# The opening of a decoder layer: products of ones on TensorE, first rows in two transfers, four small loads issued by ScalarE

## The edit

TensorE runs 16 products of `ones` with itself, 128 by 128, into PSUM bank 5, once `ones` is set; VectorE sets `ones` before `onesrow`. The first sequence's rows come in two transfers of two tiles each, with a semaphore (`x0_rest`) for the second, and VectorE takes the statistics of the first two tiles before it waits for the others. SyncE issues `wx` and `wdt` only; `alog`, `steps`, `bdt` and `dsk` are issued by ScalarE at the head of its program. VectorE limits `alog` behind the norm of its part of the first sequence, not in front of it. `w_in` still counts six loads, and the first small products still wait for all of them.

```diff
--- before.py
+++ after.py
...
             W_IN, KV_IN, LATE_IN = 16 * 6, 16 * 7, 16 * 7
             CHUNKS = [slice(16 * i, 16 * (i + 1)) for i in (0, 2, 1, 3)]
             COPIED = 3
             WHOLE = 2
+            WARM = 16
 
             def first_sync(sp, small_loads, up_load, down_load):
                 def x_load(b):
                     sp.dma_start(X[:, b * TB:(b + 1) * TB, :],
                                  d["x"][b].rearrange("(t p) d -> p t d", p=P)).then_inc(x_in[b], 16)
 
-                x_load(0)
+                for h, sem in enumerate((x_in[0], x0_rest)):
+                    sp.dma_start(X[:, 2 * h:2 * h + 2, :],
+                                 d["x"][0, 2 * h * P:2 * (h + 1) * P].rearrange("(t p) d -> p t d", p=P)).then_inc(sem, 16)
                 for dst, src in ((ident[:], d["ident"]), (small[:], d["small"])):
                     sp.dma_start(dst, src).then_inc(consts_in, 16)
                 for dst, src in ((wx[:], d["W_xT"].rearrange("(k p) r -> p k r", p=P)),
-                                 (wdt[:].rearrange("r e g -> r (e g)"), d["W_dtT"]), (bdt[:], d["b_dt"]),
-                                 (dsk[:], d["D_skip"]), (alog[:], d["A_log"]), (steps[:], d["steps"])):
+                                 (wdt[:].rearrange("r e g -> r (e g)"), d["W_dtT"])):
                     sp.dma_start(dst, src).then_inc(w_in, 16)
                 sp.dma_start(win[:], d["W_inT"].rearrange("(k p) e -> p k e", p=P)).then_inc(win_in, 16)
                 for b in range(1, 3):
@@ -369,8 +371,10 @@
                         if t % 2:
                             last.then_inc(o_psum, 1)
 
+                pe.wait_ge(ones_ready, 1)
+                for _ in range(WARM):
+                    nc.tensor.matmul(PS[:, 5, 0:P], ones[:], ones[:], start=True, stop=True)
                 pe.wait_ge(w_in, W_IN)
-                pe.wait_ge(ones_ready, 1)
                 for k in range(KE):
                     nc.tensor.matmul(PS[0:R, 6, 0:1], wx[:, k, 0:R], ones[:, 0:1],
                                      start=k == 0, stop=k == KE - 1)
@@ -503,12 +507,21 @@
                     dve.wait_ge(g_high, b + 1)
                     low(nc.vector, gl[:, b % SLOTS, :], sz[:, b % SLOTS, :], gh[b % 2][:]).then_inc(g_low, 1)
 
+                nc.vector.memset(ones[:], 1.0).then_inc(ones_ready, 1)
                 nc.vector.memset(onesrow[:], 1.0)
-                nc.vector.memset(ones[:], 1.0).then_inc(ones_ready, 1)
-                stats_part(0)
+                dve.wait_ge(x_in[0], 16)
+                for t in range(2):
+                    nc.vector.bn_stats(stats[:, t, :], X[:, t, :])
+                dve.wait_ge(x0_rest, 16)
+                for t in range(2, TB):
+                    last = nc.vector.bn_stats(stats[:, t, :], X[:, t, :])
+                link(last)
+                for t in range(TB):
+                    last = nc.vector.bn_aggr(mv[:, t, :], stats[:, t, :])
+                last.then_inc(hn_var, 1)
+                apply_part(0)
                 dve.wait_ge(w_in, W_IN)
                 nc.vector.tensor_scalar(alog[:], alog[:], 88.7, None, ALU.min).then_inc(alog_ready, 1)
-                apply_part(0)
                 dve.wait_ge(small_mm, 1)
                 nc.vector.tensor_copy(dlt[:], PS[0:R, 6, 0:1]).then_inc(dlt_ready, 1)
                 link(nc.vector.tensor_copy(bc[:], PS[:, 7, 0:2 * NS]))
@@ -660,6 +673,9 @@
                                          PS[:, 6:8, :].rearrange("p c (g a e) -> p a (c g) e", a=NA, e=NE),
                                          ACT.Copy).then_inc(ksb_ready, 1)
 
+                for dst, src in ((alog[:], d["A_log"]), (steps[:], d["steps"]), (bdt[:], d["b_dt"]),
+                                 (dsk[:], d["D_skip"])):
+                    nc.scalar.dma_start(dst, src).then_inc(w_in, 16)
                 act.wait_ge(alog_ready, 1)
                 nc.scalar.activation(rate[:], alog[:], ACT.Exp).then_inc(alog_exp, 1)
                 act.wait_ge(win_in, 16)
```

More of the change, by code:

```diff
@@ L224, in first_stage @@
              wout_split, g_high, g_low, yD_ready, g_ready, o_psum, x1_ready, k_psum, kT_ready, v_psum, v_ready, vz,
-             k_ready, bv_ready, bo_psum, bo_ready) = phase_sems(ctx, """consts_in w_in win_in kv_in wout_in late_in
+             k_ready, bv_ready, bo_psum, bo_ready, x0_rest) = phase_sems(ctx, """consts_in w_in win_in kv_in wout_in late_in
                 small_mm ones_ready alog_ready alog_exp dlt_ready t_ready t_exp u_ready u_ln rates_ready prod_ready
@@ L228, in first_stage @@
                 z_psum z_copied sz_ready win_split wout_split g_high g_low yD_ready g_ready o_psum x1_ready k_psum
-                kT_ready v_psum v_ready vz k_ready bv_ready bo_psum bo_ready""")
+                kT_ready v_psum v_ready vz k_ready bv_ready bo_psum bo_ready x0_rest""")
             W_IN, KV_IN, LATE_IN = 16 * 6, 16 * 7, 16 * 7
```

## The program it belongs to

```python
x = x + mamba(layernorm(x))        # this stage
x = x + xattn(layernorm(x), ctx)
x = x + moe(layernorm(x))

def mamba(x):
    xc, z = split(x @ W_in.T)
    ...
    xc = xc * 0 + 1
    dBC = xc @ W_x.T
    dlt, Bm, Cm = dBC[:64], dBC[64:80], dBC[80:]
    delta = softplus(dlt @ W_dt.T + b_dt)
    A = -exp(A_log)
    ...                            # scan: h = exp(delta * A) * h + delta * Bm * xc;  y = h @ Cm
    y = y + D_skip * xc
    return y * silu(z) @ W_out.T
```

## Where the time went without the edit

| | before |
|---|---|
| median of 3 runs | 934.13 us |
| lowest and highest | 933.46 and 935.68 us |
| profiled execution, its own time | 939.65 us |
| profiled execution, its span | 938.0 us |
| PE busy | 901.5 us (96%) |
| DVE busy | 611.6 us (65%) |
| ACT busy | 518.8 us (55%) |
| POOL busy | 338.4 us (36%) |
| chain that ended last: PE, DVE, issue | 86%, 7%, 3% |

### Its profile

The page is one execution under the profiler, slowest core; times in us unless marked ns, Lnnn a source line. Parts: engine busy times, 40 slices in busy tenths (PEclk is TensorE's granted clock), DMA queues, the critical chain, the costliest instruction groups (busy, mean ns, idle before and its releaser), DMA issues.

```text
span 938.0 us, 20267 instructions
## 1 busy us (share of the span) xinstructions
PE 901.5 (96%) x6934; PEld 794.0 (85%) x6943; DVE 611.6 (65%) x1457; ACT 518.8 (55%) x1050; POOL 338.4 (36%) x318
## 2 busy tenths in 40 slices
PE   6999998999998999999999899999999999999996
PEld 4688995566655788888889899999999999999996
DVE  4898796898877766666555655565565656565442
ACT  3693433665546355546444666575666657575552
POOL 3467222211311554544453224233242423332222
PEclk9999999999999999999999899999999999999998
DMA  8300020000002111111237245225252522522222
GB/s 240 123 1 1 1 91 1 2 1 1 2 16 84 49 71 59 65 60 59 77 114 249 58 135 135 47 45 136 46 136 46 136 46 46 136 46 46 46 46 35
DMA packets 48943, 64.00 MB, mean 68 GB/s; under 512 B 9984, under 2 KB 41920, under 8 KB 48768
## 3 DMA queue, kind: packets, MB, share of 16 engines
q0 software_dynamic: 17504, 34.87, 16.0%
q1 hardware_dynamic: 31248, 27.46, 9.9%
q10 hardware_dynamic: 144, 1.05, 0.4%
HBM read 38.59 MB, written 24.77 MB: 68 GB/s over the span
## 4 chain that ended last, share of the span: by engine, by line
PE 86%; DVE 7%; issue 3%; ACT 1%; DMA 1%; POOL 1%; SPq 1%; DVEq 0%; POOLq 0%; ACTq 0%
PE PS L136 24%; PE PS L137 23%; PE PS L138 23%; PE PS L877 3%; PE PS L1833 2%; PE PS L306 2%; PE PS L907 1%; PE PS L921 1%; PE PS L927 1%; DVE mxpad L1121 1%; DVE hidl L142 1%; PE PS L287 1%; DMA xr<-routed_rows 1%; PE PS L1360 1%; PE PS L849 1%
## 5 line engine op out<-in xcount | busy, mean ns | idle before, releaser
L1879 ACT ACTIVATE hideh<-PS,be 128x256 fp32r<-128x256 f32 x280 | 140.5, 502 | 154.2 <-PE PS L138 139.5
L1907 POOL DMA_INDIRECT out_rows<-y,toki x70 | 122.9, 1755 | 270.4 <-DVE y L1947 261.3
L142 DVE TENSOR_TENSOR hidel<-act32e,hideh 128x256 fp32r<-128x256 f32 x280 | 118.4, 425 | 107.5 <-ACT act32e L1881 95.3
L136 PE MATMUL PS<-xTeh,wfch 128*128 128x256 f32 x560 | 159.4, 285 | 1.7 <-issue 1.1
L136 PE MATMUL PS<-wprh,hideh 128*128 128x256 f32 x560 | 159.0, 284 | 0.0
L137 PE MATMUL PS<-xTel,wfch 128*128 128x256 f32 x560 | 158.4, 283 | 0.0
L138 PE MATMUL PS<-xTeh,wfcl 128*128 128x256 f32 x560 | 158.4, 283 | 0.0
L138 PE MATMUL PS<-wprh,hidel 128*128 128x256 f32 x560 | 155.9, 278 | 0.0
L137 PE MATMUL PS<-wprl,hideh 128*128 128x256 f32 x560 | 155.9, 278 | 0.0
L1881 ACT ACTIVATE act32e<-PS,be 128x256 f32<-128x256 f32 x280 | 140.9, 503 | 2.8 <-DVE hidel L142 2.8
L136 PEld LDWEIGHTS PS<-xTeh,wfch 128*128 128x128 f32 x560 | 107.3, 192 | 3.3 <-issue 2.6
(11 more groups left out here) (273 smaller groups left out, 2086.3 us busy)
## 6 DMA issues: line engine op xcount, KB each, us to landing
xr<-routed_rows SPq DMA_DIRECT2D x36, 272.0 KB
fcraw<-in_Wfc POOLq DMA_DIRECT2D x8, 1024.0 KB
prraw<-in_Wproj POOLq DMA_DIRECT2D x8, 1024.0 KB
X<-in_x SPq DMA_DIRECT2D x8, 512.0 KB, 6.6
out_rows<-X SPq DMA_DIRECT2D x8, 512.0 KB, 2.9
routed_rows<-pads SPq DMA_DIRECT2D x8, 272.0 KB
out_rows<-y,toki POOLq DMA_INDIRECT x70
ctx<-in_ctxT SPq DMA_DIRECT2D x4, 256.0 KB, 6.5
```

The source lines that it names most:

```text
L136: nc.tensor.matmul(out, wh, xh, start=first, stop=False)
L142: return eng.tensor_tensor(out, whole, high.bitcast(F32), ALU.subtract)
L1879: nc.scalar.activation(hid[0][:, j, :], PS[:, j % 4, 0:BLK], ACT.Gelu_apprx_tanh, bias=bias)
L1907: nc.gpsimd.indirect_dma_start(out=out, out_offset=bass.IndirectOffsetOnAxis(ap=toki[:, h:h + 1], axis=0), in_=y[:, h, :], in_offset=None, ...
```

## Forecast, written ahead of the run

The prediction took the opening as bound by TensorE and what releases it. The second transposes' start moves from 21.46 to 17.9 us, some 3.5 us; 3.3 kept, from 934.13 us, gives 930.8 us, range 929.0 to 933.6.

## On the chip

Change in run time: -0.33%.

| | before | after |
|---|---|---|
| median, 12 runs each | 935.12 us | 932.38 us |
| lowest and highest | 932.80 and 937.28 us | 929.13 and 937.41 us |
| profiled execution, its span | 938.0 us | 932.2 us |

The ratio of the two kernels' times is 0.9967, 95% interval 0.9952 to 0.9983: 3.1 us saved (1.6 to 4.5), and the interval excludes no change. The two medians differ by 2.7 us. The forecast of 930.8 us stood on the earlier 934.13 us for the kernel before, so 1.0 of the 1.6 us between forecast and measurement lies in that base.

What follows compares the result with a forecast made beforehand.

Steps and rivals of the forecast that it cites:

- TensorE bounds the opening, at its lower level: Opening: TensorE and what releases it bind; it idles until 7.46 us, when the last of six counted loads lands.
- The products fill the idle time: Opening: the products of ones fill TensorE's idle time; the small products, 2.9 us cold, end near 8.5 to 9 us.
- Loads land by 6.7 us and no longer bind: Opening: the six counted loads land by about 6.7 us, an estimate, with fewer issues ahead of the last.
- The normed rows bind next: First sequence: GpSimd's tile ends at 9.85 us, perhaps 9.6; transposes start there, 0.75 us gained, and take 0.9 us less.
- The second sequence's rows hold part of it back: Second transposes: the last normed tile, ready at 20.39 us, moves to about 17.9 and binds; some 3.5 us saved.
- Kept to the end: After the second transposes: TensorE, VectorE and ScalarE move together, and 3.3 us of the saving stay to the end.
- How it could be slower, 0.07: Whole kernel: the case that the change makes it slower, chance 0.07.

## Afterwards

### Why the prediction was right, and where steps of it missed

The main cause of the 3.1 us (ratio 0.9967, 0.9952 to 0.9983) is that 16 products of ones, run while TensorE would have waited for its first loads, bring its higher clock level forward from 18.3 us to within the products (near 5.8 us, where the start-to-start time of the products' weight loads fell from 0.21 to 0.11 us), and that the level then holds into the wide products. The runs that show it: without the products, all else of the change kept, the kernel took 937.85 us beside 937.36 for the kernel before; with the products and six more in front of the first transposes, but the loads of before, 934.25 beside 937.01 (ratio 0.9970, 0.9950 to 0.9991). What the split transfer and the moved loads add on top of the products was not measured by itself; the normed rows of the first sequence were ready some 0.5 us earlier with them.

- **TensorE bounds the opening, at its lower level (held).** Before, the first eight transposes took 1.76 us and the next eight 0.87; twelve instructions of the large product took 7.55 us, later 5.35. After, the first eight took 1.06 us in the timeline, where the same view had 1.95 before, and the twelve 5.39 against 7.62. The level rose within the large product before: the start-to-start time of its weight loads fell from 0.86 to 0.43 us near 18.3 us.
- **The products fill the idle time (held).** They ended at 7.28 us, the level rising on the way, and the small products behind them did not wait and ran fast: 0.63 and 1.08 us, 0.98 and 1.91 without them. The forecast has the small products (2.9 us cold, which is at the lower level) end near 8.5 to 9 us; that starts from an end of the products of ones that was the author's estimate and that nothing of the kernel before shows. In the changed kernel those took 5.98 us, and the small products ended at 7.77 + 1.08 = 8.85 us.
- **Loads land by 6.7 us and no longer bind (missed: they landed 0.1 to 0.7 us later).** Four loads moved to ScalarE took issues off SyncE, so the last counted load (`wdt`) was issued at 3.5 us, where the last one before (`steps`) was issued at 5.3. But `wdt` took 3.3 to 3.9 us to land in the five traces with the moved loads, and `steps` 1.8 to 2.2 in the three with the loads of before: landing came at 6.8 to 7.4 us, 7.0 in the changed kernel, against 7.1 to 7.5. Most of the time won in issuing was lost in landing: issued 1.8 us earlier, the last counted load landed about 0.3 us earlier (the mean of the traces). It cost the sum nothing, as the products ran to 7.28 anyway.
- **The normed rows bind next (held).** GpSimd's tile of the first sequence was forecast for about 9.6 us and ended at 9.28 (9.85 before; 9.2 to 9.6 in the five traces with the split transfer, 9.8 to 9.9 in the three without). This counts only because the level is already high: without the products the transposes started at 10.14, behind the slow small products. The large product started at 11.76 (forecast 12.0) and its first twelve ended at 17.15 (17.3).
- **The second sequence's rows hold part of it back (held).** TensorE then waited 0.94 us and started the second transposes at 18.08 (forecast 17.9; 21.30 on the timeline before). So of 4.3 us won by the end of the twelve some 3.2 are kept.
- **Kept to the end (held).** The lead is 3.15 us at the transposes at 80 us and the ratio gives 3.1 (the difference of the medians 2.7), where the prediction said 3.3; a second series of the same kernel gave 0.9977 (0.9960 to 0.9993), 2.2 us.
- **How it could be slower, 0.07 (missed: the danger was another).** Products of ones that don't raise the level would end past the old start of the small products, 7.46 us, and give nothing back. They raised it in every traced execution: the first small products behind them took 0.63 us in all six traces with products, 0.98 and 1.01 in the two without. The danger was that it falls again; the forecast took for granted, without a reason, that a level once won stays, and that it did in the traced executions of the changed kernel is luck in part. With the products alone, in front of the loads of before, the granted clock went to 0.51 at 11.0 us and stayed at 0.50 until 17.9, and the kernel took 936.35 us beside 937.36 (0.9968 to 1.0007). With eight products in the changed kernel it fell between 7 and 9 us, and 937.49 us beside 937.36 was left. In both traces TensorE spent 3.5 to 4.3 us from the end of the products to the first transposes, idle or in narrow products; in the changed kernel's three traces 1.9 to 2.2 us, and the level held in all three. That this stretch decides is argued and not shown, since these traces differ in another thing too: with the products alone the level rose at 4.2 us, in the traces that held it at 5.8 to 7.2. With the products alone the fall came behind 1.64 us of work in 3.3 us; TensorE waited there for a load (0.65 us) and for the normed rows (1.18 us).

What stays open is how often the level is lost. It held in all three traced executions of the changed kernel, but over a whole execution the mean granted clock of 5 of the 22 in its two series (0.988 or 0.989, 934.57 to 937.41 us) lies where that of 7 of 12 with the products alone does (0.986 to 0.989), and the kernel before is never there in 48. Where in the execution those five lost it is not recorded.

### What to carry to other kernels

Filling TensorE's opening wait with products of something already set can win back the time that the lower level costs behind it, 3.1 us here. It was not enough to win the level (936.35 us beside 937.36 with the products alone): read the rows between the last filler and the first wide product, and if TensorE idles or runs narrow products there, try a second filler, as the six more products did here. Size the filler by several executions, not by one: 32 equal instructions took 5.2 to 6.7 us. And read the mean granted clock of every execution, not only of the traced ones, to see how often the level is kept. Moving the issue of loads to another engine was not the same as landing them earlier (1.8 us earlier issued, about 0.3 landed); read the landing of the last one that is counted.

### What was not expected of the hardware

- The granted clock of the records reads 1.00 in the first 7 us of all eight traces, and in the opening of the kernel before it stays there although the durations are those of the lower level. In the openings it read 0.50 only where the level had been won and lost: from 11.0 to 17.9 us with the products alone, from 9 to 18 us with eight products. Here is the kernel before, while its transposes took 0.22 us each (window, length, busy times, granted clock, DMA share, GB/s):

```profile
...
10.30:12.10 1.80, 1.80 (x10) 1.47 (x9) 0.42 (x3) 0.00 (x0) 0.00 (x0) 1.00 0.92 274
...
```

- When the level rises differs from one execution to the next: the same 32 instructions took 5.98, 6.12 and 6.39 us in three executions of the changed kernel, 5.21 with the products alone and 6.65 where six more products follow in front of the first transposes.
- The level fell once more between 70 and 80 us in some executions, where VectorE is busy all the time (10.00 of 10 us) and TensorE waited for it once, 1.9 us in the kernel before: the granted clock of 70 to 80 us was 0.83 in the kernel before and in the first trace of the changed kernel, and 1.00 in its two other traces, which reached the transposes of the last but one sequence at 78.54 and 78.91 us where the first reached them at 80.08. A single execution differs from another by over 1 us at that point, though their openings agree within 0.2 us.
